# Row maxima of an attention kernel: turned before they are split, and prologue transfers in another order

**Profiler page.** How to read it: one execution, slowest core, us unless ns; L and a number is a source line. 1 busy time by engine, 2 the same in 40 slices (tenths; PEclk the granted TensorE clock), 3 DMA queues, 4 the chain that set the end, 5 groups by cost and what they waited for, 6 DMA issues and landing times.

```text
span 526.3 us, 7958 instructions
## 1 busy us (share of the span) xinstructions
PE 494.8 (94%) x2711; PEld 363.5 (69%) x2711; DVE 297.7 (57%) x452; ACT 254.7 (48%) x453; POOL 246.6 (47%) x309
## 2 busy tenths in 40 slices
PE   4799999999999999999699999999999999999994
PEld 3775656665656666556368888888888888888883
DVE  6737879888888877789623333425244333432224
ACT  1046778888888878787632223222232222232221
POOL 6746476766675866344123143432525225341222
PEclk9959999999999999999999999999999999999998
DMA  6946877878897857771105000140001500012002
GB/s 170 215 102 170 239 200 220 245 209 223 249 242 199 213 157 202 199 215 44 42 0 201 1 1 0 61 179 0 0 0 60 179 0 0 14 66 80 1 0 82
DMA packets 39154, 61.58 MB, mean 117 GB/s; under 512 B 4609, under 2 KB 24145, under 8 KB 38609
## 3 DMA queue, kind: packets, MB, share of 16 engines
q1 hardware_dynamic: 37696, 59.31, 39.8%
q10 hardware_dynamic: 1424, 1.84, 1.7%
HBM read 35.40 MB, written 17.04 MB: 100 GB/s over the span
## 4 chain that ended last, share of the span: by engine, by line
PE 49%; DVE 2%; issue 0%; DVEq 0%; ACT 0%
PE gu_ps L1242 31%; PE acc_ps L1253 15%; PE gu_ps L1092 1%; DVE low_table L718 1%; PE o_ps L1075 1%; DVE y_sb L827 0%; PE t_ps L1061 0%; PE tr_ps L1083 0%; DVE y_sb L831 0%; DVE attn L708 0%; DVE hid L820 0%; DVE silu L815 0%; DVEq L126 0%; ACT probs L896 0%; DVE rden L703 0%
## 5 line engine op out<-in xcount | busy, mean ns | idle before, releaser
L896 ACT ACTIVATE probs<-t_ps 128x512 f32<-128x512 f32 x256 | 148.0, 597 | 37.8 <-PE t_ps L1061 23.5
L695 DVE TENSOR_REDUCE negmax<-s_ps 128x4 f32<-128x1024 f32 x128 | 150.6, 1217 | 23.7 <-PE s_ps L1043 23.5
L1242 PE MATMUL gu_ps<-xt_hi,w_sb 128*128 128x512 f32 x352 | 139.1, 395 | 0.4 <-DVE hid L820 0.4
L1242 PE MATMUL gu_ps<-xt_lo,w_sb 128*128 128x512 f32 x352 | 139.0, 395 | 0.0
L636 POOL TENSOR_TENSOR hid_lo<-hid,hid_hi 128x512 fp32r<-128x512 f32 x44 | 57.0, 1295 | 144.4 <-ACT hid_hi L995 144.4
L1061 PE MATMUL t_ps<-q_st,keys 67*128 67x512 f32 x256 | 111.8, 452 | 5.0 <-DMA q_st<-m_rows 3.3
L815 DVE SCALAR_TENSOR_TENSOR silu<-th,gu_ps 128x512 f32<-128x512 f32 x44 | 30.3, 688 | 136.8 <-ACT th L987 136.8
L1043 PE MATMUL s_ps<-keys,q_st 65*128 65x256 f32 x512 | 84.6, 288 | 1.3 <-DMA q_st<-qt_parts 1.3
L1043 PEld LDWEIGHTS s_ps<-keys,q_st 65*128 65x128 f32 x512 | 80.2, 194 | 6.7 <-issue 1.7
L987 ACT ACTIVATE th<-gu_ps,half_gs 128x512 f32<-128x512 f32 x44 | 30.3, 689 | 108.5 <-PE gu_ps L1242 108.5
L1242 PEld LDWEIGHTS gu_ps<-xt_hi,w_sb 128*128 128x128 f32 x352 | 66.1, 188 | 17.3 <-issue 0.8
(11 more groups left out here) (77 smaller groups left out, 441.4 us busy)
## 6 DMA issues: line engine op xcount, KB each, us to landing
q_st<-qt_parts SPq DMA_DIRECT2D x120, 128.0 KB, 3.9
w_scratch<-weights SPq DMA_DIRECT2D x16, 528.0 KB, 4.6
w_sb<-w_scratch SPq DMA_DIRECT2D x16, 528.0 KB, 4.9
x_scratch<-x_ring SPq DMA_DIRECT2D x8, 512.0 KB, 3.7
c_res<-x_scratch SPq DMA_DIRECT2D x4, 1024.0 KB, 5.3
out<-y_sb SPq DMA_DIRECT2D x16, 256.0 KB, 2.0
x_ring<-x SPq DMA_DIRECT2D x7, 512.0 KB, 5.8
k_raw<-ctx_t SPq DMA_DIRECT2D x28, 128.0 KB, 2.9
```

The costliest lines, as they stand in the source:

```text
L695: dve.tensor_reduce(negmax[u % 2][:, 4 * t:4 * t + 4], s_ps[t % 2][:, :, :], AX.X, ALU.max, negate=True).then_inc(max_done, 1)
L896: act.activation(probs[n % PSLOTS][:, :], t_ps[j % 2][:, :], ACT.Exp, scale=RSCALE).then_inc(exp_done, 1)
L1242: mm = pe.matmul(gu_ps[slot][:, half, :], as_kind(w[:, k, i * P:(i + 1) * P]), as_kind(part[:, k, :]), start=(k == 0 and part is xt_hi), s ...
```

**Old kernel.**

| what | us |
|---|---|
| time, median of 3 runs (lowest, highest) | 529.45 (528.78, 532.77) |
| the profiled execution's own time | 528.13 |
| its span | 526.3 |
| TensorE busy | 494.8 (94%) |
| VectorE busy | 297.7 (57%) |
| ScalarE busy | 254.7 (48%) |
| GpSimd busy | 246.6 (47%) |
| four low-word tests on VectorE (low_table, L718), first piece of the chain of waits from 215 to 262 us, at 250.35 us | 4.64 |

**Task.**

```python
qh = layernorm(x).reshape(B, S, KV, G, D).transpose(0, 2, 3, 1, 4)
scores = jnp.einsum('bkgsd,bktd->bkgst', qh, kh) / scale
weights = jax.nn.softmax(scores, axis=-1)
out = jnp.einsum('bkgst,bktd->bkgsd', weights, vh)
x = x + jnp.tanh(g_xattn[0]) * out
g = jnp.einsum('th,ih->ti', layernorm(x), gate_w) * gate_s
u = jnp.einsum('th,ih->ti', layernorm(x), up_w) * up_s
x = x + jnp.tanh(g_ffn[0]) * (jnp.einsum('ti,hi->th', silu(g) * u, down_w) * down_s)
```

**Patch.** The maxima are turned as they are (16 columns), and VectorE makes the high and the low block from the turned tile. The two blocks lie at partitions 0 and 32 of a tile of 48, with 16 zero rows between them, so a unit's transfer now places three rows of q_st. ScalarE copies no maxima any more. In the prologue the placing of unit 0 comes ahead of the loads of keys 1 and x 2; the scales are loaded in batch 1; weight moves start at unit 2; keys for batch 1 are split a unit later; the four tests on VectorE go to units 22, 23, 25 and 26, and ScalarE's half sums run one per unit in 8 to 23 and two per unit in 26 to 29.

```diff
+FIRST_MOVE = 2
 def weight_moves(b, k):
-    at = sum(2 if v % UNITS == 2 and v < 4 * UNITS else 1 for v in range(UNITS * b + k))
-    return W_ORDER[at:at + (2 if k == 2 and b < 4 else 1)] if b < B - 1 else []
-SUMMED = WPIECES - 4
+    u = UNITS * b + k
+    at = sum(2 if v % UNITS == 2 else 1 for v in range(FIRST_MOVE, u))
+    return W_ORDER[at:at + (2 if k == 2 else 1)] if FIRST_MOVE <= u < ALL - UNITS else []
+MAXED = {22: 8, 23: 9, 25: 10, 26: 11}
+SUMMED = [n for n in range(WPIECES) if n not in MAXED.values()]
+def halves_summed(u):
+    if 8 <= u < 24:
+        return [u - 8]
+    return [2 * u - 36, 2 * u - 35] if 26 <= u < 30 else []
...
-        m_parts = [sb(att, f"m_parts{h}", [P, 2, UH * ST], F32R) for h in range(2)]
-        m_rows = [sb(att, f"m_rows{h}", [2 * UH * ST, P]) for h in range(2)]
+        m_rows = [sb(att, f"m_rows{h}", [MROWS * UH * ST, P], F32R) for h in range(2)]
...
@@ sync: prologue
-            for k in range(UNITS):
+            for k in range(UNITS - 1):
                 pass_first_high(k)
             load_v(0)
-            sp.wait_ge(keys_done, 2)
-            load_k(1)
+            place_maxima(0)
+            pass_first_high(UNITS - 1)
             load_x(2)
-            place_maxima(0)
-            sp.dma_start(gs_col[:, :], gate_s).then_inc(scales_in, 16)
...
@@ sync: step
+                if u == 0:
+                    place_maxima(1)
+                    sp.wait_ge(keys_done, 2)
+                    load_k(1)
                 if u + 4 < ALL:
                     pass_q(u + 4)
-                if turned_early(u) < ALL:
-                    place_maxima(turned_early(u))
+                if 0 < u < ALL - 1:
+                    place_maxima(u + 1)
...
@@ gpsimd
-            def split_maxima(u):
-                pool.wait_ge(max_done, PAIRS * (u + 1))
...
-                pool.tensor_scalar(m_parts[u % 2][:, 0, :], negmax[u % 2][:, :], 1.0, 0.0, ALU.mult, ALU.add).then_inc(m_hi_done, 1)
-                pool.wait_ge(m_hi_done, u + 1)
-                pool.tensor_tensor(m_parts[u % 2][:, 1, :], negmax[u % 2][:, :], m_parts[u % 2][:, 0, :].bitcast(F32),
-                                   ALU.subtract).then_inc(m_lo_done, 1)
...
@@ vector
-            def copy_maxima(u):
+            def maxima_rows(u):
                 dve.wait_ge(m_turned, u + 1)
-                dve.wait_ge(m_in[u % 2], 16 * (u // 2))
-                dve.tensor_copy(m_rows[u % 2][:, :], tr_ps[0:2 * UH * ST, 0:P]).then_inc(m_copied, 1)
+                if u >= 2:
+                    dve.wait_ge(m_in[u % 2], 16 * (u // 2))
+                high, low = (m_rows[u % 2][n * UH * ST:(n + 1) * UH * ST, :] for n in (0, MROWS - 1))
+                turned_maxima = tr_ps[0:UH * ST, 0:P]
+                dve.tensor_copy(high, turned_maxima).then_inc(m_hi_done, 1)
+                dve.wait_ge(m_hi_done, u + 1)
+                dve.tensor_tensor(low, turned_maxima, high.bitcast(F32), ALU.subtract).then_inc(m_copied, 1)
...
@@ vector: step
-                if started and turned_early(u) < ALL:
-                    copy_maxima(turned_early(u))
+                if u == 1:
+                    for t in range(ST):
+                        batch_moments(2, t, t == 0)
+                if u + 1 < ALL:
+                    maxima_rows(u + 1)
...
-                if first and k == 0:
-                    for t in range(ST):
-                        batch_moments(2, t, t == 0)
+                if u in MAXED:
+                    largest_low_word(MAXED[u])
...
-                    if b == LAST and k == 1:
-                        for n in range(SUMMED, WPIECES):
-                            largest_low_word(n)
...
@@ tensor
             def turn_maxima(u):
-                pe.wait_ge(m_lo_done, u + 1)
-                pe.transpose(tr_ps[0:2 * UH * ST, 0:P], m_parts[u % 2][:, :, :].rearrange("p a n -> p (a n)").bitcast(F32),
-                             ident[:, :]).then_inc(m_turned, 1)
+                pe.wait_ge(max_done, PAIRS * (u + 1))
+                pe.transpose(tr_ps[0:UH * ST, 0:P], negmax[u % 2][:, :], ident[:, :]).then_inc(m_turned, 1)
...
@@ tensor: scores of unit 1
-                if t == 1:
+                if t == 0:
                     pe.wait_ge(qt_lo_done, 1)
                     turn_maxima(0)
...
@@ tensor: step 0
                 else:
                     keep_busy(SPARE, o_ps)
+                    pe.wait_ge(qt_copied, 1)
+                    turn_maxima(early)
                 shifted(b, k, 2, True)
...
                 shifted(b, k, 3, True)
-                if not started:
-                    pe.wait_ge(qt_copied, 1)
-                    turn_maxima(early)
```

More of the change, by code:

```diff
@@ L45 @@
 ZROW = NPART * D
-HIROW, LOROW = ZROW + 1, ZROW + 2
-SROWS, DROWS = ZROW + 1, ZROW + 3
+HIROW, MROWS = ZROW + 1, 3
+SROWS, DROWS = ZROW + 1, ZROW + 1 + MROWS
 VW = 32
@@ L108, in scored_in @@
     return [divmod(n, PAIRS) for n in range(first, min(first + PAIRS, PAIRS * UNITS * B))]
-def turned_early(u):
-    return u + 1
 def x_loaded(b):
@@ L147, in build @@
         low_words = [sb(top, f"low_words{h}", [P, HALF], BF16) for h in range(2)]
-        low_table = sb(top, "low_table", [P, 2 * SUMMED + WPIECES - SUMMED])
+        low_table = sb(top, "low_table", [P, 2 * len(SUMMED) + len(MAXED)])
         low_col = sb(top, "low_col", [P, 1])
@@ L215, in build @@
         ones_set = sem("ones_set")
+        rows_zeroed = sem("rows_zeroed")
         first_turned = sem("first_turned")
@@ L237, in build @@
         m_hi_done = sem("m_hi_done")
-        m_lo_done = sem("m_lo_done")
         m_turned = sem("m_turned")
@@ L343, in place_maxima @@
                 sp.wait_ge(m_copied, u + 1)
-                sp.dma_start(q_st[u % QSLOTS][HIROW:LOROW + 1, :, :].bitcast(F32), m_rows[u % 2][:, :]).then_inc(m_in[u % 2], 16)
+                sp.dma_start(q_st[u % QSLOTS][HIROW:DROWS, :, :].bitcast(F32),
+                             m_rows[u % 2][:, :].bitcast(F32)).then_inc(m_in[u % 2], 16)
             def load_weights(n):
@@ L378, in _, with load_scales @@
             sp.dma_start(gates[:, 1:2], g_ffn.partition_broadcast(P)).then_inc(gates_in, 16)
-            for k in range(UNITS):
+            for k in range(UNITS - 1):
                 pass_first_high(k)
             load_v(0)
-            sp.wait_ge(keys_done, 2)
-            load_k(1)
+            place_maxima(0)
+            pass_first_high(UNITS - 1)
             load_x(2)
-            place_maxima(0)
-            sp.dma_start(gs_col[:, :], gate_s).then_inc(scales_in, 16)
-            sp.dma_start(us_col[:, :], up_s).then_inc(scales_in, 16)
-            sp.dma_start(down_row[:, :], down_s.partition_broadcast(P)).then_inc(scales_in, 16)
+            def load_scales():
+                sp.dma_start(gs_col[:, :], gate_s).then_inc(scales_in, 16)
+                sp.dma_start(us_col[:, :], up_s).then_inc(scales_in, 16)
+                sp.dma_start(down_row[:, :], down_s.partition_broadcast(P)).then_inc(scales_in, 16)
             def step(b, k, first, last):
@@ L403, in step @@
                     load_v(b + 1)
+                if b == 1 and k == 1:
+                    load_scales()
                 if k == 3 and norming:
@@ L420, in next_x @@
             def next_x(b, k):
-                if k == 1:
+                if k == (1 if b else 2):
                     if b >= 2:
@@ L548, in keys_for @@
                 keys_low(b, h)
-            def split_maxima(u):
-                pool.wait_ge(max_done, PAIRS * (u + 1))
-                if u >= 2:
-                    pool.wait_ge(m_turned, u - 1)
-                waited(pool, pool_passed)
-                pool.tensor_scalar(m_parts[u % 2][:, 0, :], negmax[u % 2][:, :], 1.0, 0.0, ALU.mult, ALU.add).then_inc(m_hi_done, 1)
-                pool.wait_ge(m_hi_done, u + 1)
-                pool.tensor_tensor(m_parts[u % 2][:, 1, :], negmax[u % 2][:, :], m_parts[u % 2][:, 0, :].bitcast(F32),
-                                   ALU.subtract).then_inc(m_lo_done, 1)
             def values(b, h, reused):
@@ L584, in _ @@
             norm_batch(1, True)
-            split_maxima(0)
             pool.wait_ge(tanh_done, 1)
@@ L593, in step @@
                 norming = not last and b is not NORMS
-                if turned_early(u) < ALL:
-                    split_maxima(turned_early(u))
+                if k == 0 and not first and not last:
+                    keys_for(b + 1, 0)
                 if k == 0 and not last:
-                    keys_for(b + 1, 0)
                     queries(b + 1, 1, True)
                 if k == 1:
+                    if first:
+                        keys_for(b + 1, 0)
                     if norming:
@@ L693, in maxima @@
                 if t == 0 and u >= 2:
-                    dve.wait_ge(m_lo_done, u - 1)
+                    dve.wait_ge(m_turned, u - 1)
                 dve.tensor_reduce(negmax[u % 2][:, 4 * t:4 * t + 4], s_ps[t % 2][:, :, :], AX.X, ALU.max,
@@ L716, in largest_low_word @@
```

(31 more changed lines are left out.)

**After the run.** Run time went up by 0.59%.

The changed kernel takes 531.81 us (median of 22 runs, 527.24 to 543.03), the kernel before 528.51 us beside it (22 runs). The ratio is 1.0059, 95% interval 1.0032 to 1.0085: slower by about 0.6%, where 14 us less had been forecast. The profiled execution took 541.98 us, ten more than the median, and its mean granted clock was 0.962 where the median of the runs is 0.974; so its trace is read for where time goes, and sizes are taken from the runs.

What follows compares the result with a forecast made beforehand. The first 42 us were taken as bound by one small transfer, later units by a loop with no engine full. Savings of 3 + 4 + 5 + 2 = 14 us gave 516 us, range 509 to 524 us.

Steps and rivals of the forecast that it cites:

- Placing the first maxima ahead of keys and x: Start of kernel: unit 0's maxima rows, issued before 1 MB of keys and x, land near 24.5 us; 3 us saved.
- about 4 more at the clock: First units: without TensorE's pause the clock should hold, where unit 2 took 10.7 us against 7.3 later; about 4 us.
- The shorter loop: Later units: two GpSimd steps leave the loop, VectorE gets one subtraction; 0.1 to 0.2 us per unit of 29, 5 us.
- The larger transfer of the maxima: Each unit's maxima transfer grows from 32 to 48 rows; claimed to cost nothing that is seen.
- The half clock is paid once, at the start, and goes away: TensorE at clock 0.50 from 30 to 40 us, 0.99 later; without the pause it should hold, about 4 us.
- The low-word tests out of unit 29: End of attention: 4.64 us off the chain, partly returning in units 22 to 26 and on ScalarE; net 2 us.
- The way to the other side: All 32 units: VectorE's extra 0.28 us on the path (9 us), clock lowered anyway; 534 us; slower by over 1%: 0.03.
- The clock half of it: First units: another wait lowers the clock all the same; part of the case ending at 534 us, no separate size.
- the forecast's terms without the clock: Earlier first maxima 3 us, shorter loop 5 us, low-word tests moved out of unit 29 2 us.

**Why the prediction was wrong.**

The main cause that the kernel became slower and not faster: the change moved one load of x (that of batch 3) from unit 1 to unit 2, behind two weight copies. A unit is one of the 32 steps of attention. VectorE, which takes its work in program order, waited 5.5 us for this load ahead of the maxima rows, TensorE stood 4.5 us in the profiled execution, and 10 us at half clock followed. With that one load put back alone the kernel took 525.4 us instead of 531.8, a ratio to the kernel before of 0.9946 (0.9908 to 0.9985) instead of 1.0059 (1.0032 to 1.0085): 6 us of the missing 16. The rest is spread over smaller causes, and some of it is open.

The step of the prediction that failed: it summed gains for the transfers that the change makes earlier, and put those that it makes later at nothing, without a reason. Point by point:

- Placing the first maxima ahead of keys and x saves 3 us, and about 4 more at the clock. The gain came: unit 1 started at 30.8 us instead of 38.2, 7.4 us earlier. But the prediction took the gain at unit 1 for a gain at the end. In the changed kernel it was used up at unit 4 (60.75 against 60.89 us), most of it by the late x: units 3 and 4 start 13.5 us apart instead of 7.2. And the clock, which was to hold, was at half from about 39 to 42 us, behind a wait of 0.4 us for the maxima of unit 2.
- The scale loads had no price either. They went from the prologue into unit 5, in front of a weight copy, x and queries; the maxima of unit 7 then landed 5.9 us after their issue and TensorE waited 2.1 us. With only that load of x put back they landed 6.0 us after it, and 7 us at half clock followed a wait of 2.2. With x and scales both put back they landed in 2.9 us, and the ratio was 0.9896 (0.986 to 0.9932), 1.6% under the changed kernel. The scales' own share, 2.6 us by the ratios, is not settled, since its interval overlaps the one before it.
- The shorter loop gives 0.1 to 0.2 us per unit, 5 us. The mechanism was right: little disturbed, four units took 27.97 us instead of 28.85, 0.22 us per unit. The sum was not: with the maxima turned unsplit and nothing else moved, the ratio was 1.0002 (0.996 to 1.0045). The prediction looked at the wait that the change removes (5.8 us for GpSimd) and not at the next one. In the kernel before, the maxima had landed only 0.04 to 0.7 us before their use in every fourth unit, and the shorter unit and the longer landing used that up. TensorE then waited 6.8 us for the transfer in that run (2.7 of them in the prologue). As an estimate by span x clock, that kernel is 3.2 us shorter at full clock, and 3.7 us more are lost to the clock.
- The larger transfer of the maxima, 48 rows instead of 32, costs nothing that is seen. Mis-sized: the landing went from 2.3 to 2.8 us. Yet no run shows it as the cause of the loss. In the kernel before, 48 rows alone gave 1.0039 (0.9993 to 1.0084), so at most 0.8%. In the changed kernel, 32 rows again gave 532.4 us, and with x and scales back 0.9905 against 0.9896; but these two runs needed one more small operation on VectorE, which gives back part of what the faster landing saves.
- The half clock is paid once, at the start, and goes away. Wrong in kind: in these traces every wait of TensorE for the transfer of the maxima of 1.2 us or more in a unit stood in front of a stretch at half clock, and some of the shorter ones did. The median mean clock was 0.983 before and 0.974 after; by the same estimate 9.0 and 13.8 us are lost. At full clock the changed kernel is 1.8 us shorter (515.7 against 517.5); the clock takes 4.8 us and turns that into a loss.
- The low-word tests out of unit 29 save 2 us net. Not settled by a run of their own. With x, scales and weight moves back, units 26 to 31 took 37.9 us against 40.1, as forecast; with the weight moves as changed they took 41.9, since two weight loads of unit 26 stand ahead of the maxima of unit 28.
- The way to the other side named in the prediction was VectorE's extra 0.28 us in every unit, ending at 534 us. That its time lies near the measured 531.8 is in part luck: TensorE's only wait for the maxima rows in the changed kernel was the 4.5 us one behind the late x. The clock half of it ("another wait in the first units lowers the clock all the same") is what happened.

Putting the weight moves back too gave 0.9883 (0.9845 to 0.992), no difference from 0.9896 that these runs can show. Between this and the forecast (0.975) some 7 us stay open. Span x clock splits them as an estimate: this kernel is 6.4 us shorter at full clock than the kernel before on that chip (511.5 against 517.9 us), where the forecast's terms without the clock make 10, and it gets 0.6 us back from the clock, where the forecast had 4. Its median run had a clock of 0.985, as the kernel before had on that chip (0.984). The later split of the keys, the half sums and the low-word tests were put back in no run.

The Trainium skill, "DMA: Bandwidth & Descriptors", section on queues, rings and completion order, says that each DMA engine consumes a queue's descriptors in ring order. The trace is in line with it: the maxima of unit 7 landed 6.0 us after their issue where the scales, a weight copy, x and queries (1.8 MB) had been issued in the 6 us ahead of them, and in 2.9 us where the scales were not among these.

**What to carry to other kernels.**

When a change moves transfers, list for each moved one what stands ahead of it in its new place and which engine, working in order, will wait for it first; what a transfer made earlier wins can be lost again to those made later, as here. Before a loop is shortened, read how long before its use each of its transfers lands: here the spare was 1.2 to 1.6 us in three units of four and down to 0.04 us in the fourth, and with the loop shortened alone that wait came next, 4.1 us of it behind the first unit. Where TensorE sets the time, count every new wait with the clock behind it, and compare span x clock as well as span.

**What the runs showed of the hardware.**

- Short waits can bring the clock down. With the maxima turned unsplit and nothing else moved, waits of 1.00 and 0.83 us for maxima were each followed by a stretch of 4 us at a mean granted clock of 0.57, and the unit that held it took 8.3 us instead of 6.66. With the loads of x and the scales and the weight moves back in their old places, waits of 1.02 and 0.80 us were followed by none, so the length of the wait alone does not tell. The Trainium skill, "TensorE: Matmul & The Clock Gate", part 1, says that an idle TensorE falls to half its clock and a busy one gets it back; the rows agree on both levels.
- One more row block on a small transfer lengthens its landing by 0.4 to 0.5 us (2.3 to 2.8 us, 16 to 24 KB), though its bytes are few. Its semaphore is updated four times per transfer instead of three. The Trainium skill, "DMA: Bandwidth & Descriptors", section on why a DMA increments its semaphore by 16, says that the number of DMA engines follows from the outermost dimensions of both sides: two engines for 2 and 32 rows, three for 3 and 48. The counts of updates agree, since by the same section the issuing engine adds the rest itself, as one update more.
- Most of the spread between executions of one kernel goes with the clock: with x, scales and weight moves back, a run at a mean clock of 0.990 took 518.22 us and one at 0.980 took 523.66 us. Span x clock is 511.2 and 511.5 us.
